# A two-stage DCT after a group normalisation: batches of 16 groups in a ring of 40, other places for the f16 banks, and the low half of x behind the statistics

### What does this kernel compute?

```python
x: (16, 256, 128, 128) float32
def _gn(v, G=32, eps=1e-5):           # over 8 channels of one image
    g = v.reshape(B_, G, C_ // G, H_, W_)
    m = jnp.mean(g, axis=(2, 3, 4), keepdims=True)
    s = jnp.var(g, axis=(2, 3, 4), keepdims=True)
    return ((g - m) / jnp.sqrt(s + eps)).reshape(v.shape)
def _dct(x):                          # Wx, Wy: 128 x 128 DCT matrices
    y = jnp.einsum('bchw,vw->bchv', x, Wx)
    return jnp.einsum('bchv,kh->bckv', y, Wy)
x = x + _dct(_gn(x))
```

### What was edited?

Batches from group 64 on have 16 groups (seven f16 banks in each, at the odd places from 3); before that they have 4, 4 and seven times 8 groups, without f16 banks (until now f16 banks began at group 24, three in each batch of 8). The ring has 40 places for 32. Statistics go 23 groups ahead for 15; the lead grows by one at eight steps from 26 to 54. In a step of VectorE the low half of x comes behind the statistics, and not ahead of them.

```diff
-BATCH = 8
-RING = 32
+BATCH = 16
+RING = 40
...
-FIRST_BATCHES = (BATCH // 2, BATCH // 2)
+FIRST_BATCHES = (4, 4, 8, 8, 8, 8, 8, 8, 8)
...
-STATS_AHEAD = CHAIN_AHEAD + BATCH
+STATS_AHEAD = CHAIN_AHEAD + 8
+MORE_AHEAD = range(26, 58, 4)
 SINGLE_LOADS = 4
-HALVED_PLACES = (3, 5, 7)
-FIRST_HALVED_BATCH = 4
+HALVED_PLACES = (3, 5, 7, 9, 11, 13, 15)
+FIRST_HALVED_BATCH = 9
...
+            def stats_at(g):
+                if g in FIRST_STATS:
+                    return FIRST_STATS[g]
+                first = g + STATS_AHEAD + sum(1 for more in MORE_AHEAD if more < g)
+                return first, first + (2 if g in MORE_AHEAD else 1)
+
             def step(g):
                 chain_at(g, 0)
                 if inside(g - RESIDUAL_LAG):
                     residual(g - RESIDUAL_LAG)
+                chain_at(g, 1)
+                for ahead in range(*stats_at(g)):
+                    if inside(ahead):
+                        group_stats(ahead)
                 if x_split_at(g) is not None:
                     low_of_x(x_split_at(g))
-                chain_at(g, 1)
-                for ahead in range(*FIRST_STATS.get(g, (g + STATS_AHEAD, g + STATS_AHEAD + 1))):
-                    if inside(ahead):
-                        group_stats(ahead)
                 chain_at(g, 2)
```

More of the change, by code:

```diff
@@ L94, in build @@
     groups = x.shape[0] * x.shape[1] // IMAGES
-    assert groups % RING == 0
     sizes = [*FIRST_BATCHES, *[BATCH] * ((groups - sum(FIRST_BATCHES)) // BATCH)]
@@ L234, in _ @@
             for s in range(RING // PAIR):
-                sp.wait_ge(stored[s], (groups // RING + (2 if s == RING // PAIR - 1 else 0)) * 16)
+                sp.wait_ge(stored[s], ((groups - s * PAIR + RING - 1) // RING + (2 if s == (groups - 1) % RING // PAIR else 0)) * 16)
         @block.vector
```

### What did one profiled run look like?

How to read it: one execution, slowest core, us unless ns; L and a number is a source line. 1 busy time by engine, 2 the same in 40 slices (tenths; PEclk the granted TensorE clock), 3 DMA queues, 4 the chain that set the end, 5 groups by cost and what they waited for, 6 DMA issues and landing times.

```text
span 1626.7 us, 54211 instructions
## 1 busy us (share of the span) xinstructions
PE 1600.3 (98%) x21350; PEld 1591.7 (98%) x21350; DVE 1564.1 (96%) x2827; ACT 1309.8 (81%) x2297; POOL 1335.0 (82%) x1518
## 2 busy tenths in 40 slices
PE   7899999999999999999999999999999999999998
PEld 6899999999999999999999999999999999999997
DVE  7899999999999999999999999999999999999995
ACT  4588888888888888888888888878888888888886
POOL 3578888888888888888888888888888888888886
PEclk8999999999999999999999999999999999999999
DMA  9999999999999999999999999999999999999966
GB/s 280 367 352 341 342 344 340 342 333 340 339 344 345 335 340 340 345 338 344 334 342 341 348 336 332 341 351 336 338 337 340 343 341 338 337 338 350 335 201 183
DMA packets 667084, 540.43 MB, mean 332 GB/s; under 512 B 8272, under 2 KB 536784, under 8 KB 666832
## 3 DMA queue, kind: packets, MB, share of 16 engines
q10 hardware_dynamic: 528416, 268.45, 56.4%
q1 hardware_dynamic: 138416, 268.52, 48.9%
HBM read 268.50 MB, written 268.44 MB: 330 GB/s over the span
## 4 chain that ended last, share of the span: by engine, by line
PE 95%; DVE 3%; DMA 1%; issue 1%; ACT 0%; SPq 0%; POOL 0%; DVEq 0%; POOLq 0%; ACTq 0%
PE t_ps L507 46%; PE y_ps L520 14%; PE y_ps L522 14%; PE y_ps L523 14%; PE t_ps L504 3%; PE t_ps L503 3%; PE t_ps L502 3%; DVE part_stats L246 1%; DVE x_ring L336 1%; DMA x_ring<-x_dram 1%; SPq L224 0%; POOL tl L450 0%; ACT th L388 0%; ACT t_sb L388 0%; PE chain_ps L538 0%
## 5 line engine op out<-in xcount | busy, mean ns | idle before, releaser
L450 POOL TENSOR_TENSOR tl<-t_sb,th 128x1024 f16<-128x1024 f32 x512 | 1093.5, 2136 | 255.4 <-ACT t_sb L388 154.3
L507 PE MATMUL t_ps<-dct,x_ring 128*128 128x128 f32 x6728 | 868.5, 280 | 12.2 <-ACT t_sb L388 6.3
L507 PEld LDWEIGHTS t_ps<-dct,x_ring 128*128 128x128 f32 x6728 | 796.7, 193 | 13.2 <-ACT t_sb L388 7.4
L388 ACT ACTIVATE th<-t_ps,inverse 128x512 f16<-128x512 f32 x841 | 581.8, 692 | 176.4 <-PE t_ps L507 149.4
L520 PE MATMUL y_ps<-dh,th 128*128 128x128 f16 x4096 | 712.0, 219 | 2.2 <-POOL tl L450 1.1
L523 PE MATMUL y_ps<-dh,tl 128*128 128x128 f16 x4096 | 712.2, 219 | 0.0
L522 PE MATMUL y_ps<-dl,th 128*128 128x128 f16 x4096 | 712.1, 219 | 0.0
L336 DVE SCALAR_TENSOR_TENSOR x_ring<-y_ps,undo,x_ring 128x1024 f32<-128x1024 f32 x513 | 651.7, 1270 | 12.6 <-PE y_ps L523 12.4
L246 DVE BATCH_NORM_STATS2 part_stats<-x_ring 128x6 f32<-128x512 f32 x1024 | 652.1, 679 | 4.7 <-DMA x_ring<-x_dram 4.7
L388 ACT ACTIVATE t_sb<-t_ps,inverse 128x512 f32<-128x512 f32 x841 | 584.6, 695 | 0.0
L520 PEld LDWEIGHTS y_ps<-dh,th 128*128 128x128 f16 x4096 | 401.5, 98 | 4.5 <-POOL tl L450 1.9
(11 more groups left out here) (40 smaller groups left out, 575.2 us busy)
## 6 DMA issues: line engine op xcount, KB each, us to landing
out_dram<-x_ring ACTq DMA_DIRECT2D x255, 1024.0 KB, 10.4
x_ring<-x_dram SPq DMA_DIRECT2D x254, 0.5 KB, 9.9
x_ring<-x_dram SPq DMA_DIRECT2D x4, 512.0 KB, 6.5
out_dram<-x_ring ACTq DMA_DIRECT2D x1, 512.0 KB, 5.7
out_dram<-x_ring ACTq DMA_DIRECT2D x2, 256.0 KB, 5.1
dct<-dct_dram SPq DMA_DIRECT2D x1, 64.0 KB, 1.8
```

Source lines behind the costliest of these rows:

```text
L388: last = nc.scalar.activation(into, t, ACT.Identity, scale=gain)
L450: nc.gpsimd.tensor_tensor(tl[:, g % SPLIT_RING, :], t_sb[:, g % T_RING, :], th[:, g % SPLIT_RING, :], ALU.subtract).then_inc(tl_done, 1)
L507: last = nc.tensor.matmul(into, x_ring[:, s, i * P:(i + 1) * P], dct[:, :], start=first, stop=True, skip_group_check=True)
```

### What were the times without the change?

| | us |
|---|---|
| median of 3 runs (lowest, highest) | 1627.97 (1627.94, 1629.01) |
| the profiled execution | 1628.53 |
| its span | 1626.7 |
| TensorE busy | 1600.3 |
| VectorE busy | 1564.1 |
| ScalarE busy | 1309.8 |
| GpSimd busy | 1335.0 |

### What was predicted before the run?

The prediction took TensorE as the limit, with room left on VectorE. A gain of 8.1 us from the batches of 16 against 3.5 us for lost f16 banks gave -4.6 us: 1623.4 us, between 1618 and 1631.

### Did it help?

The edit hardly moved the run time (+0.26%).

| | before | after |
|---|---|---|
| median of 9 runs each, us | 1629.09 | 1633.10 |
| ratio, 95% interval | | 1.0026, 1.0018 to 1.0035 |
| span of the profiled execution, us | 1626.7 | 1631.3 |
| TensorE busy, us | 1600.3 | 1599.0 |
| VectorE busy, us | 1564.1 | 1493.5 |

The change made the kernel 0.26% slower, 4.0 us by the medians.

A forecast was written before the change was run, and what follows sets the result against it.

The forecast's parts named there:

- the one on the ring: Loads: 40 places with statistics 23 groups ahead leave 17 groups for store and reload, as 32 and 15 did; no new waits.
- The limit: Long middle: TensorE, busy 400.00 us in a window of 400, is the limit; VectorE's fullness is partly waiting for GpSimd.
- The gain of the batches of 16: TensorE, per 16 groups: seven f16 banks for six and two fewer chain matmuls, -0.29 us; over 28 batches -8.1 us.
- The share of the two chain matmuls: TensorE, per 16 groups: two fewer chain matmuls bring -0.06 us, an estimate, within the -0.29 us.
- The price of the later f16 banks: Groups 24 to 63 lose 15 f16 banks at 0.23 us each: +3.5 us.
- The rival: Low half meets GpSimd's subtraction in full; ScalarE waits some 0.6 us longer in each of 28 batches: about 1640 us; slower 0.15.

### Why the prediction failed

**Main cause of the slower time: the larger ring, near the start.** The first loads into the ring wait for no store. With 40 places for 32, eight more groups, 4.2 MB, are asked for before loads are held back by stores, while the DMA engines are already full (351 GB/s before the change, 368 after). Between 80 and 130 us loads then carry 11.30 MB where they carried 8.34, the median store lands after 19.9 us for 11.9, the issue of a store lasts up to 6.5 us and leaves ScalarE idle for up to 4.3 us of it, ScalarE doesn't empty the t banks, and TensorE waits. With the ring of 40 put into the kernel before, and nothing else changed, the kernel took 1637.8 us, 8.8 us more; with a ring of 36 it took 1633.6 us, 4.6 us more.

The traces give the price. Loads between 80 and 130 us, and the delay that grows between groups 14 and 32:

| | loads, MB | delay, us |
|---|---|---|
| the kernel before | 8.34 | 0 |
| the changed kernel, places opened two at a time | 9.44 | 3.5 |
| the kernel before with a ring of 36 | 10.54 | 6.4 |
| the changed kernel | 11.30 | 8.6 |
| the kernel before with a ring of 40 | 11.46 | 8.7 |

That is 2.8 to 3.2 us for each MB of surplus, near the 2.7 us that 1 MB takes at the 367 GB/s of that stretch: the delay is about the time that the surplus transfers take. Each row is one execution.

The step that failed is the one on the ring. The prediction said that 40 places with statistics 23 groups ahead leave 17 groups for store and reload, as 32 and 15 did, and expected no new waits for loads. No new wait for loads did come: VectorE waits for them 4.5 us in all, before it was 4.7. But this counts only the later turns of the ring, in which every load waits for a store. It left out the first turn, where the price of more places is traffic, and the wait came through the stores, on ScalarE. The term missing from the sum is +8.6 us between groups 14 and 32. It isn't given back at the end: with the ring of 40 alone the issuing of loads ends 112 us before the end of the span, for 88 us before, but TensorE sets the time there.

**The limit was named rightly for the long middle.** The prediction held that TensorE sets the pace there and that VectorE's fullness was in part waiting for GpSimd. In the changed kernel VectorE's busy time in the window from 400 to 800 us fell from 392.7 to 376.3 us, with TensorE at 400.0 in both. With the low half put back ahead of the statistics, a low half took 1163 ns in place of 736 and the kernel 1633.1 us, the same: the order moves idle time only.

**The gain of the batches of 16 was nearly right.** Seven f16 banks for six and two fewer chain matmuls were to bring 0.29 us per 16 groups and 8.1 us in all; the traces show 0.28 us between groups 112 and 448, and 7.1 us from group 64 to the end. The share of the two chain matmuls, 0.06 us of the 0.29, was an estimate for which no row was given, and no run separates it from the f16 bank.

**The price of the later f16 banks held.** It was put at 15 banks of 0.23 us, 3.5 us. From group 32 to 64, which holds 12 of them, the trace shows 2.7 us, 0.22 for each; the other three lie in the stretch where the store issues set the time. The parts, with -0.2 us from the start, make +8.6 + 2.7 - 7.1 - 0.2 = 4.0 us, the delay of the last group. But the banks couldn't simply have been kept: with f16 banks from group 24 on and the rest of the change as it is, the kernel took 1825.5 us.

**The rival was real, but not here.** The prediction named as the strongest way to a slower end that the low half meets GpSimd's subtraction in full, at about 1640 us through ScalarE's wait for the root. In the changed kernel this doesn't happen: a low half takes 0.74 us there (mean from 400 to 1200 us). With f16 banks from group 24 on it does, in nearly every low half, and costs far more, through VectorE itself: a low half takes 2.12 us. Which of the two it is seems to depend on where VectorE stands in the cycle when the first low halves come; with f16 banks from group 64 only, VectorE had waited for stage 2 shortly before (1.4 us between 200 and 240 us). That the early low halves and not something else put it behind is argued, from the fact that the program from group 64 on is the same, and not shown. With the old order and the same early f16 banks the state didn't come, and the kernel took 1636.0 us.

**What stays open:** whether the ring of 40 can be filled for nothing. With its additional places opened two at a time over 60 groups, the changed kernel took 1630.2 us, and still had store issues of up to 5.9 us; no run holds the additional places back until the crowded stretch is over. Nor is there a run of the batches of 16 with a ring of 32.

### What carries over to other kernels?

More places in a ring are paid for when it is first filled: if the transfers are near their limit there, the surplus loads slow the stores, and a compute engine that issues those stores stands still with them. Count the first turn of a ring apart from the steady one: here the delay was about the time of the surplus transfers. A collision that shows as a long instruction had two lasting phases here with the same steady program, so an order that is free in one run may be kept free only by what comes before it.

### What did the runs show of the hardware?

- **An issue can be long.** The issue of a 1 MB store on ScalarE's queue took 0.38 us in most cases, and in the changed kernel 6.51 us at the worst, while loads and stores together moved 367 GB/s; ScalarE was idle for 4.34 us of that. The Trainium skill, in DMA: Bandwidth & Descriptors, section "Issuing engines are not separate DMA queues", calls the time that a sequencer takes to start a transfer usually small beside the transfer. That holds for 0.38 against a median landing of 10.4 us (300 to 500 us), not for 6.51 against 19.9 (80 to 130 us); the measurement decides.
- **An exclusive meeting of VectorE and GpSimd.** The low half reads two operands from SBUF; it took 0.73 us alone and up to 2.65 us when it began behind the subtraction of GpSimd, and wherever that made it longer it ended 0.53 to 0.57 us behind the subtraction. The few subtractions that began during a low half took 2.2 to 2.7 us and not 2.14. The residual, which reads one of its two operands from PSUM, and the statistics of a group, two instructions with one operand each, took at most 1.29 us. The Trainium skill says in SBUF — State Buffer, section "Who interferes with whom", that a VectorE instruction with two SBUF inputs and a GpSimd instruction that reads SBUF contend, and that such contention is an exclusive lock. The traces agree: whichever of the two began later was the longer for it.
- **The clock after a stall.** In the changed kernel TensorE was busy for 1.5 of the 4 us from 104 to 108 us; then its granted clock was 0.50 of full, the lower of its levels (1.2 GHz), for some 3 us, with TensorE busy. Windows of the kernel after:

```profile
104.00:106.00 2.00, 0.89 (x8) 0.69 (x7) 0.00 (x0) 0.01 (x1) 0.14 (x1) 1.00 1.08 357
106.00:108.00 2.00, 0.58 (x5) 0.58 (x6) 1.56 (x7) 2.00 (x5) 0.00 (x0) 1.00 1.10 385
...
109.00:110.00 1.00, 1.00 (x13) 1.00 (x10) 0.94 (x2) 1.00 (x3) 1.00 (x1) 0.50 1.04 312
110.00:111.00 1.00, 1.00 (x10) 1.00 (x9) 0.04 (x1) 0.84 (x2) 1.00 (x2) 0.50 1.16 364
111.00:112.00 1.00, 1.00 (x6) 1.00 (x6) 1.00 (x1) 0.00 (x0) 0.97 (x2) 0.50 1.12 399
```

The clock isn't the cause of the loss: with the old order of the low half TensorE was busy for 1.6 of the same 4 us, its clock was 1.00 between 80 and 120 us, and it lost 8.3 us from group 14 to 32, where the changed kernel lost 8.6. Nor did such a stall always bring the lower clock.
